# Attention heads in pairs on partitions 0-63 and 64-127, with position rows made three pairs ahead

### What is the reference?

```python
scores = jnp.einsum('bhqd,bhkd->bhqk', Q, K) * scale
c2p = jnp.einsum('bhqd,shd->bhqs', Q, pos_key) * scale
c2p = jnp.take_along_axis(c2p, rel_pos[None, None, :, :], axis=-1)     # rel_pos = clip(k - q + 64, 0, 127)
p2c = jnp.einsum('bhkd,shd->bhks', K, pos_query) * scale
p2c = jnp.take_along_axis(p2c, p2c_pos[None, None, :, :], axis=-1)
scores = scores + c2p + jnp.swapaxes(p2c, -1, -2)
probs = jax.nn.softmax(scores, axis=-1)
ctx = jnp.einsum('bhqk,bhkd->bhqd', probs, V)
```

### What does the change do?

Two heads form a pair: the even head's operand rows lie on partitions 0-63, the odd head's on 64-127, with parts and end values interleaved in 64 rows. The rows are written into three DRAM images (one for queries, two for keys), which the prologue fills with fixed values, and three loads stack four heads. A slot computes two tiles of both heads of a pair; the matmuls of the two heads alternate. Both sides' position rows are made three pairs ahead, and both loads of a pair are issued a whole pair ahead; the windows have four slots instead of three and the skew buffer six instead of four. The skew buffer keeps the four windows of a row together. Four banks rotate for scores and position rows together. The preparation of the next batch runs two heads earlier, and the key-side windows of the first and last tile edges are a plain float32 matmul with 128 rows instead of a turn with 64.

```diff
-LEAD = 4
+NPAIR = NH // 2
+PLEAD = 3
+PREP = 2
-NW = 3
-SK = 4
+NW = 4
+SK = 6
-S_BANK, PT_BANK, PV_BANK, RAW, AUX = 0, 3, 5, 6, 7
+RING_BANKS = 0, 1, 2, 6
+PT_BANK, PV_BANK, AUX = 3, 5, 7
+def ring_order():
+    seq = []
+    for u in range(-H, NH + H):
+        for half in range(2):
+            k, i = u // 2, 2 * (u % 2) + half
+            if 0 <= k < NPAIR:
+                seq += [("s", score_count(2 * k + a, i)) for a in range(2)]
+            if half == 0 and 0 <= k + PLEAD < NPAIR:
+                seq += [("r", raw_count(2 * (k + PLEAD) + a, u % 2)) for a in range(2)]
+    return seq
...
-        parts_dram = dram("parts", [2, H, QK_ROWS, T], BF16).ap()
-        ends_dram = dram("end_parts", [3, 2, 2 * H, T], BF16).ap()
+        qk_img = dram("qk_rows", [3, 2 * H, HROWS, T], BF16).ap()
...
-        q_rows = sb("q_rows", [ROWS, RING * QG, T], BF16)
-        k_rows = sb("k_rows", [ROWS, RING * QG, 2, KW], BF16)
+        q_rows = sb("q_rows", [P, RPAIRS, T], BF16)
+        k_rows = sb("k_rows", [P, RPAIRS, 2, KW], BF16)
...
+        def write_k_parts(eng, i):
+            j, step, count = ROWS_OF_PART[1][i]
+            for img in (1, 2):
+                dst = bass.AP(qk_img.tensor, img * IMG + j * T, [[ROW_STEP * T, P], [step * T, count], [1, T]])
+                eng.dma_start(dst, part[i][:, 1, :].unsqueeze(1).to_broadcast([P, count, T])).then_inc(parts_out, 16)
...
+            def load_key_side(u):
+                sp.wait_ge(w_out[1][u % 2], slot_count(u, 2))
+                if u >= NW:
+                    sp.wait_ge(s_ps, score_count(u - NW, NB - 1) + 1)
...
+                src = bass.AP(skew_dram, skew_at(u, 1), [[NB * WIN - 1, P], [1, NB * WIN]])
+                sp.dma_start(winp[:, u % NW, :, :].rearrange("p n w -> p (n w)"), src).then_inc(p_in[u % NW], 16)
...
             def slot(u):
-                if 0 <= u + 2 < NH:
-                    load_skewed(u + 2)
+                if u % 2 == 0 and 0 <= k + 1 < NPAIR:
+                    for a in range(2):
+                        load_key_side(2 * (k + 1) + a)
+                    for a in range(2):
+                        load_query_side(2 * (k + 1) + a)
...
-                if 0 <= u + LEAD < NH:
-                    write_skewed(u + LEAD, 0)
-                    write_skewed(u + LEAD, 1)
+                if 0 <= k + PLEAD < NPAIR:
+                    for a in range(2):
+                        write_skewed(2 * (k + PLEAD) + a, u % 2)
...
+            def bank_free(kind, count):
+                at = RING_AT[kind, count]
+                if at >= 4:
+                    was, n = RING_SEQ[at - 4]
+                    pe.wait_ge(scored if was == "s" else m_done, n + 1)
+
+            def base_pair(k, i):
+                heads = 2 * k, 2 * k + 1
+                for u in heads:
+                    bank_free("s", score_count(u, i))
+                cut = i * P + SPAN
+                for seg in (1, 0):
+                    for u in heads:
+                        lo, hi = half_rows(u)
+                        bank = ring_bank("s", score_count(u, i))
+                        q = q_rows[lo:hi, k % RPAIRS, i * P:(i + 1) * P]
+                        if seg == 1:
+                            mm(ps[:, bank, 0:cut], q, k_rows[lo:hi, k % RPAIRS, 1, 0:cut], True, False)
+                        else:
+                            mm(ps[:, bank, cut:T], q, k_rows[lo:hi, k % RPAIRS, 0, cut - SPAN:KW], False, False)
...
                 if i == 0:
-                    turn(ps[:, bank, 0:SPAN], w[SPAN:P, 0, P:WIN], id_sb[SPAN:P, SPAN:P], False, False)
+                    mm(ps[:, bank, 0:SPAN], w[:, 0, P:WIN], id_sb[:, SPAN:P], False, False)
...
+                    if 0 <= k < NPAIR:
+                        base_pair(k, i)
+                    if half == 0 and 0 <= k + PLEAD < NPAIR:
+                        raw_pair(k + PLEAD, u % 2)
+                    if 0 <= k < NPAIR:
+                        turn_windows(2 * k, i)
+                        turn_windows(2 * k + 1, i)
+                    if 0 <= kt < NPAIR:
+                        turn_probs(2 * kt, it)
+                        turn_probs(2 * kt + 1, it)
...
+            for k in range(2):
+                act.dma_start(tab_img[k].rearrange("(g a) r s -> (a r) g s", a=2),
+                              q_rows[:, 3:4, 0:P].to_broadcast([P, H // 2, P])).then_inc(tab_zeroed, 16)
+            for i in range(3):
+                act.dma_start(qk_img[i, 0:H].rearrange("(g a) r t -> (a r) g t", a=2),
+                              q_rows[:, i:i + 1, :].to_broadcast([P, H // 2, T])).then_inc(img_fixed, 16)
```

More of the change, by code:

```diff
@@ L44 @@
 NP = len(PARTS)
-QK_ROWS = NP * D
-CONST = 64
-ROWS = CONST + 9
+HROWS = 64
+ROW_STEP = HROWS // D
+Q_END_ROWS = (6, 7, 14), (15, 22, 23)
+K_END_ROWS = 30, 31, 38
 RW = C + 2
@@ L60, with score_count, raw_count, ring_bank @@
 STORE_ORDER = [0, 2, 1, 3, 5, 4, 7, 6]
-S_BANK, PT_BANK, PV_BANK, RAW, AUX = 0, 3, 5, 6, 7
+RING_BANKS = 0, 1, 2, 6
+PT_BANK, PV_BANK, AUX = 3, 5, 7
+def score_count(u, i):
+    return 8 * (u // 2) + 2 * i + u % 2
+def raw_count(u, side):
+    return 4 * (u // 2) + 2 * side + u % 2
+def ring_order():
[8 more added lines that the diff above has]
+    return seq
+RING_SEQ = ring_order()
+RING_AT = {item: i for i, item in enumerate(RING_SEQ)}
+def ring_bank(kind, count):
+    return RING_BANKS[RING_AT[kind, count] % 4]
 def aux_order():
     seq = []
+    seq += [(name, 0) for name in ("hT", "q", "k", "ends", "D", "v")]
     for u in range(-H, NH + H):
-        h, n, p = u % H, u // H + 1, u // H - 1
-        prep, post = n < B, p >= 0
-        if h == 1 and prep:
+        h, p = u % H, u // H - 1
+        hp, n = (u + PREP) % H, (u + PREP) // H + 1
+        prep, post = 0 < n < B, p >= 0
+        if hp == 1 and prep:
             seq.append(("hT", n))
-        if h == 2 and prep:
-            seq += [("q", n), ("k", n)]
+        if hp == 2 and prep:
+            seq.append(("q", n))
         if h % QG == 3 and 0 <= (u - 7) // QG < NG:
@@ L91, in aux_order @@
             seq.append(("rank", p))
+        if hp == 2 and prep:
+            seq.append(("k", n))
+        if hp == 4 and prep:
+            seq.append(("ends", n))
+        if hp == 5 and prep:
+            seq.append(("D", n))
     return {k: i for i, k in enumerate(seq)}
 AUXN = aux_order()
-EARLY_BANK = {"q": PT_BANK + 1, "k": PV_BANK, "ends": RAW, "D": S_BANK}
+EARLY_BANK = {"q": PT_BANK + 1, "k": PV_BANK, "ends": RING_BANKS[3], "D": RING_BANKS[0]}
 def aux_bank(name, n):
@@ L214, in adaln_layer @@
         mod_rows = pT_flat[0:B * 8, at + 14 * P:at + 15 * P]
-        tab_part = e_part
+        tab_part = [e_part[i][:, 0:2 * P].rearrange("p (k s) -> p k s", k=2) for i in range(3)]
         wbuf = [pT_flat[:, WCAT * i:WCAT * (i + 1)] for i in range(4)]
@@ L263, in adaln_layer @@
         raw_ps, t_made, m_done = sem("raw_ps"), sem("t_made"), sem("m_done")
-        w_out = [sem(f"w_out{i}") for i in range(2)]
+        w_out = [[sem(f"w_out{side}{a}") for a in range(2)] for side in range(2)]
         c_in = [sem(f"c_in{i}") for i in range(NW)]
@@ L288, in adaln_layer, with half_rows @@
         LOADS = 7
[L289 to L293, removed]
+        N_STACK = 3
+        N_PARTS = 9 + 6
+        IMG = 2 * H * HROWS * T
+        def half_rows(u):
+            return HROWS * (u % 2), HROWS * (u % 2) + HROWS
         def stack_count(g):
@@ L302, in bcast_rows, with write_q_parts, write_q_ends, write_k_ends @@
             return rowsb[:, i, :].unsqueeze(1).to_broadcast([P, NB, C])
[L304 to L314, removed]
+        def write_q_parts(eng, i):
+            j, step, count = ROWS_OF_PART[0][i]
+            dst = bass.AP(qk_img.tensor, j * T, [[ROW_STEP * T, P], [step * T, count], [1, T]])
+            eng.dma_start(dst, part[i][:, 0, :].unsqueeze(1).to_broadcast([P, count, T])).then_inc(parts_out, 16)
+        def write_k_parts(eng, i):
[3 more added lines that the diff above has]
+                eng.dma_start(dst, part[i][:, 1, :].unsqueeze(1).to_broadcast([P, count, T])).then_inc(parts_out, 16)
+        def write_q_ends(eng, i):
+            first, second = Q_END_ROWS[0][i], Q_END_ROWS[1][i]
+            dst = bass.AP(qk_img.tensor, first * T, [[(second - first) * T, 2], [HROWS * T, 2 * H], [1, T]])
+            eng.dma_start(dst, e_part[i][0:4 * H, :]).then_inc(parts_out, 16)
+        def write_k_ends(eng, i):
+            dst = bass.AP(qk_img.tensor, IMG + K_END_ROWS[i] * T, [[IMG, 2], [HROWS * T, 2 * H], [1, T]])
+            eng.dma_start(dst, e_part[i][4 * H:P, :]).then_inc(parts_out, 16)
         block = ctx.enter_context(nc.Block())
@@ L372, in write_skewed @@
-                sp.dma_start(dst, stage[:, u % 2, NB * k:NB * (k + 1), :]).then_inc(w_out[u % 2], 16)
+                dst = bass.AP(skew_dram, skew_at(u, side), [[NB * WIN, P], [WIN, NB], [1, P]])
+                sp.dma_start(dst, stage[:, u % 2, NB * side:NB * (side + 1), :]).then_inc(w_out[side][u % 2], 16)
             def parts_to_dram(n):
```

(135 more changed lines are left out.)

205 lines of the change are left out of this document (88 added, 117 removed).

### What did one profiled run look like?

The page is one execution under the profiler, slowest core; times in us unless marked ns, Lnnn a source line. Parts: engine busy times, 40 slices in busy tenths (PEclk is TensorE's granted clock), DMA queues, the critical chain, the costliest instruction groups (busy, mean ns, idle before and its releaser), DMA issues.

```text
span 1218.7 us, 25043 instructions
## 1 busy us (share of the span) xinstructions
PE 1095.7 (90%) x8215; PEld 788.9 (65%) x8215; DVE 750.2 (62%) x2101; ACT 740.0 (61%) x1312; POOL 610.7 (50%) x583
## 2 busy tenths in 40 slices
PE   4299999999999999999899899999999988999980
PEld 3176667665666666676667666666666557999980
DVE  7676567685657665766767576667655463333336
ACT  2377677876766676668667777777777511333330
POOL 5355246547534863675376558626242221444445
PEclk8589999998989999999999999999989999999995
DMA  9899998998898999998998999999976352666646
GB/s 254 206 304 269 307 304 248 287 311 253 238 301 248 284 264 302 279 261 264 320 292 245 291 292 282 264 310 277 306 236 173 84 157 60 201 207 207 202 149 211
DMA packets 372044, 303.14 MB, mean 249 GB/s; under 512 B 26845, under 2 KB 360222, under 8 KB 371774
## 3 DMA queue, kind: packets, MB, share of 16 engines
q1 hardware_dynamic: 360896, 288.00, 82.2%
q0 software_dynamic: 4544, 9.38, 2.1%
q10 hardware_dynamic: 6478, 4.17, 1.2%
HBM read 202.56 MB, written 100.92 MB: 249 GB/s over the span
## 4 chain that ended last, share of the span: by engine, by line
PE 64%; DVE 11%; DMA 8%; SPq 5%; issue 4%; ACT 4%; POOL 3%; DVEq 0%; POOLq 0%
PE ps L511 39%; PE ps L612 13%; PE ps L514 9%; DMA winp<-skewed 6%; DVE score L1194 2%; POOL expert_rows L1049 2%; ACT pT L870 1%; DVE stage L1183 1%; ACT score L876 1%; DMA pT<-expert_rows 1%; POOL x_pair L998 1%; ACT L901 1%; ACT L899 1%; SPq L372 1%; PE ps L787 1%
## 5 line engine op out<-in xcount | busy, mean ns | idle before, releaser
L1006 POOL TENSOR_TENSOR mask_t<-mask_sb,D_sb 128x512 f32<-128x512 f32 x256 | 265.6, 1048 | 355.9 <-DVE stage L1183 355.8
L1194 DVE CUSTOM_DVE_ANT_0 score<-ps,winc 128x512 f32<-128x512 f32 x512 | 332.8, 686 | 127.8 <-PE ps L514 122.7
L870 ACT ACTIVATE pT<-ps 128x512 f32<-128x512 f32 x512 | 278.7, 595 | 208.1 <-PE ps L612 201.6
L876 ACT ACTIVATE score<-score,low 128x512 f32<-128x512 f32 x512 | 341.5, 720 | 16.4 <-DVE low L1194 16.1
L612 PE MATMUL ps<-id_sb,score 128*128 128x128 f32 x2048 | 281.3, 282 | 9.9 <-ACT pT L870 9.9
L612 PEld LDWEIGHTS ps<-id_sb,score 128*128 128x128 f32 x2048 | 231.9, 144 | 21.0 <-issue 10.4
L514 PE MATMUL ps<-id_sb,winp 128*128 128x128 f32 (+1 forms) x1024 | 235.8, 288 | 0.0
L1183 DVE TENSOR_TENSOR stage<-ps,mask_t 128x512 f32<-128x512 f32 x256 | 176.0, 688 | 77.8 <-PE ps L511 64.1
L511 PE MATMUL ps<-k_rows,q_rows 73*128 73x320 bf16 (+3 forms) x1024 | 202.4, 279 | 16.0 <-DMA winp<-skewed 15.7
L514 PEld LDWEIGHTS ps<-id_sb,winp 128*128 128x128 f32 (+1 forms) x1024 | 137.5, 142 | 70.7 <-issue 29.6
L511 PE MATMUL ps<-pT 128*128 128x128 f32 (+1 forms) x940 | 160.9, 328 | 6.9 <-DMA pT<-in_wpq 6.1
(11 more groups left out here) (197 smaller groups left out, 989.3 us busy)
## 6 DMA issues: line engine op xcount, KB each, us to landing
skewed<-stage SPq DMA_DIRECT2D x256, 256.0 KB, 4.1
winc<-skewed SPq DMA_DIRECT2D x128, 512.0 KB, 5.3
winp<-skewed SPq DMA_DIRECT2D x128, 512.0 KB, 6.5
pT<-in_w_cat SPq DMA_DIRECT2D x39, 576.0 KB, 4.0
k_rows<-parts SPq DMA_DIRECT2D x64, 168.0 KB
q_rows<-parts SPq DMA_DIRECT2D x32, 192.0 KB
parts<-part SPq DMA_DIRECT2D x14, 384.0 KB
pT<-expert_rows SPq DMA_DIRECT2D x39, 130.0 KB, 2.2
```

Source lines behind the costliest of these rows:

```text
L870: act.activation(pT[:, u % NPT, :, i * P:(i + 1) * P], ps[:, PT_BANK + o % 2, :].rearrange("p (n q) -> p n q", n=NB), ACT.Copy).then_inc(p ...
L876: act.activation(score[:, o % NS, :], score[:, o % NS, :], ACT.Exp, scale=-1.0, bias=low[:, o % NS:o % NS + 1]).then_inc(exps, 1)
L1006: pool.tensor_tensor(mask_t[:, 2 * (u % 2) + k, :, :], mask_sb[:, :].unsqueeze(1).to_broadcast([P, NB, P]), D_sb[:, n % 2, k, :, h].unsque ...
L1194: dve.tensor_tensor_reduce(score[:, o % NS, :], ps[:, S_BANK + o % 3, :], winc[:, w0:w0 + T], -1.0, 3.0e38, ALU.add, ALU.min, low[:, o % N ...
```

### How fast was the old version?

| | us |
|---|---|
| median of 3 runs | 1218.88 |
| lowest, highest | 1212.8, 1226.88 |
| profiled execution, its own time | 1220.55 |
| its span in the trace | 1218.7 |
| PE busy | 1095.7 (90%) |
| DVE busy | 750.2 (62%) |
| ACT busy | 740.0 (61%) |
| POOL busy | 610.7 (50%) |
| DMA queue q1, share of 16 engines | 82.2% |

### What did the forecast say?

The prediction took PE as the attention's limit, DMA nearly one too and binding after the change. From 1218.9 us, minus 42 in attention, plus 6 in the prologue, it expected 1183 us, 8 times in 10 between 1135 and 1220.

### Did it help?

Change in run time: +3.6%.

| | before | with the change |
|---|---|---|
| median, us | 1222.88 (1212.8 to 1239.09) | 1263.2 (1262.16 to 1264.98) |
| ratio to before | | 1.036, 95% interval 1.028 to 1.044 |
| span of the profiled execution | 1218.7 | 1261.3 |
| PE busy | 1095.7 | 1022.1 |
| first score minimum starts | 59.14 | 78.89 |

The slowest of the four executions before (1239.09 us) was in a slower state of the core, and the ratio leaves it out; the other three have a median of 1218.88 us. The kernel is slower by 3.6%, about 44 us, against a forecast of 3% faster. Between the two traces the difference is 42.6 us, and it lies in two places: 19.8 us ahead of the first score, and 22.6 us between the first score and the last (877.1 to 899.7 us, differences of the table's rows). The time from the last score to the end, with the experts in it, is the same.

A forecast was written before the change was run, and what follows sets the result against it.

The forecast's parts named there:

- Halving TensorE's bfloat16 matmuls saves 0.87 us a head: Attention: score and position matmuls, 1.75 us a head, run as paired 64-row halves; 111 us over 128 heads if nothing else binds.
- DMA will bind, at an estimated 6.5 us a head: Attention: DMA, at share 0.99, limits a head to 6.5 us instead of 6.83; 0.33 us saved, 42 us in all.
- Bank waits cost TensorE part of its gain, not the end: Attention: four shared banks make both score minima end before the next base pair; no size given, end unaffected if DMA binds.
- The prologue comes 6 us later: Prologue: about 4 MB more writes and six heads' position rows instead of four; about 6 us later.
- The forecast of the other side: Whole kernel: full DMA, image bytes costing 0.2 us a head, paired bank waits, longer prologue; 1248 us; slower by over 1%: 0.13.

### Why was the prediction wrong?

**The main cause.** The kernel took 1263.2 us because one load kept GpSimd waiting, and everything behind it in GpSimd's queue with it. The change moved the preparation of the next batch two heads earlier. So GpSimd's 10 us split of queries and keys came into the slot in which GpSimd also waits for the modulation rows of the residual, a load from DRAM. GpSimd works through its instructions in order, so that wait (66.8 us in 7 waits, against 13.7 us in 5 before) stood ahead of the masks and the split; the masks came late, VectorE waited 47.4 us for them, and the score minima behind them kept TensorE waiting in turn. With the residual moved one slot later, behind that slot's masks, and nothing else, the kernel took 1213.5 us instead of 1263.2; with only the residual's loads issued two slots earlier it took 1214.3 us. Either edit takes away more than the whole loss of about 44 us. That the wait is the cause is shown; that it grew because the preparation came earlier, and because the load now stands behind four window loads instead of two, is read from the trace and the diff: no run put either back by itself. This is the step of the prediction that failed: its sum had terms for TensorE, the DMA engines, the banks and the prologue, and none for GpSimd's queue, which was busy for only 50% of the span before. The wait in it cost 51.2 us.

**"Halving TensorE's bfloat16 matmuls saves 0.87 us a head"**: right in kind and nearly in size, partly by luck. Query-key matmuls went from 202.4 to 105.2 us, the position matmuls against queries from 52.4 to 27.3 us and those against keys from 51.8 to 26.5 us. So these groups had 2.40 us a head and not the 1.75 us of the prediction, and lost 1.15 us of it. TensorE's busy time over the attention fell by less, from 840.7 us to 745.0 us in the kernel with the residual moved, 0.75 us a head. A part of the difference is that the key-side windows of the tile edges, for which the prediction had no term, grew from 256 matmuls in 70.6 us to 512 in 92.0 us. The Trainium skill, "TensorE: Matmul & The Clock Gate", "Measured speedup vs the span model", gives 3.07 times for four row tiles of 32 rows at once. By that, two halves of 64 rows should overlap, and this trace agrees: half the busy time at 279 and 283 ns for one.

**"DMA will bind, at an estimated 6.5 us a head"**: wrong for the kernel as changed. The DMA share fell from 0.99 to 0.91 in 500 to 640 us, and moving one instruction of GpSimd, with the same bytes, took away 50 us. With the residual moved the share over 75 to 930 us is 0.93 at 297 GB/s, more bytes a second than the 287 that the prediction took for nearly full, and the attention takes 6.63 us a head (848.5 us over 128), near the 6.5 of the estimate. Whether DMA is a limit there stays open: no run changed the bytes of the attention. Bytes a head did rise, from 1.96 MB to about 2.05 (41.05 MB in 20 heads by 40 stores), about as forecast.

**"Bank waits cost TensorE part of its gain, not the end"**: the wait was named, its weight was not. TensorE waited 0.3 us for the minima before and 78.2 us after, and it still does with the residual moved (78.6 us in 118 waits). Without the GpSimd stall the time from the first minimum to the last is 848.5 us, against 877.1 before: of 95.7 us saved on TensorE 28.6 came off the time. The waits for the minima are large enough to hold the missing 67 us, but that they do is not shown. With the position rows spread over both halves of a slot, in the kernel that still has the stall, they were 67.1 us against 71.6 (110 to 900 us), so it isn't the bunching of the reads. The batches show where the gain is lost:

| us | first batch | each of the second to the seventh (mean) | eighth batch |
|---|---|---|---|
| before | 103.1 | 112.3 | 100.5 |
| with the residual moved | 104.8 | 108.9 | 90.1 |

These run from the first minimum of a batch to that of the next, the eighth to its last minimum. Only the eighth prepares no next batch, and it keeps 10.5 us, against 3.3 us in each of the middle ones (differences of the table, from the unrounded starts). So much of the gain is lost where the next batch is prepared: the tenth slot takes 10.3 us with the residual moved against 6.8 before, and TensorE's waits for the minima are 8.1 to 12.7 us in each of the other batches against 5.3 us in the eighth. Why the tenth slot is long stays open.

**"The prologue comes 6 us later"**: 19.8 us. The term was mis-sized. It looked at bytes (4 MB) and at six heads' position rows instead of four. The bytes of the fill were a small part: with a quarter of the image fill the first score came 1.6 us earlier. Moving the three fill copies from VectorE to ScalarE, for which there was no term, gave 6.6 us more. The rest, 11.5 us, is open; the two more heads' rows are in it and were not measured alone.

**The forecast of the other side** (1248 us) came within 15 us of the measured 1263.2 by luck: its reasons were added bytes, bank waits and the prologue, and none was the wait in GpSimd's queue. Of the three only the prologue was shown to cost time.

In sum: predicted 42 us saved in the attention and 6 us lost ahead of it. Shown: 28.6 us saved, 51.2 us lost again to one wait in GpSimd's queue (899.7 against 848.5 us), and 19.8 us lost ahead.

### What carries over to other kernels?

Where a change shifts a block of work to another slot, list for every engine what then stands in that slot's queue, also for the engine that is half idle: here a wait for a load, ahead of work that others needed, cost 50 us on an engine that was busy half the time. The sign in the profile of before is a small wait of such an engine (13.7 us in 5 times here) that sits ahead of something with little slack. And a saving on the busiest engine counts only until the next limit: here 28.6 of 95.7 us reached the time. Before halving TensorE's time, add up what it would wait for the reader of its banks, and look at the slots in which the next batch is prepared by themselves.

### What did the runs show of the hardware that was not expected?

Three casts of 128x512 elements on VectorE took 10.38 us together while GpSimd ran two memsets, the shortest 0.57 us and the longest 6.16, and the last ended soon after GpSimd's second memset (at 12.95 and 12.66 us). In the kernel with the copies moved to ScalarE, a VectorE copy of 128x2 elements took 3.19 us and ended with that memset (12.14 and 12.11 us); in the changed kernel, where no memset ran beside it, it took 0.17 us. The Trainium skill, "SBUF — State Buffer", "Who interferes with whom", says that a copy or cast of VectorE can claim a port pair that it shares with GpSimd, and that the later of the two is then blocked entirely; the trace agrees in kind. Its times fit that rule; no run took the memsets away.

The granted clock does not explain the result. The changed kernel took 1262.16 and 1263.33 us at a mean granted clock of 0.937 and 0.938, and 1263.07 and 1264.98 us at 0.918 and 0.917. The two kernels without the stall had 0.939 and 0.964 in their profiled executions, and spans of 1208.5 and 1209.0 us.
